# Three heads' F sums of the first row group taken from the shared edge mask, and the kept masks multiplied with G and F at once

## The edit

In the first row group the rest masks of three of the four heads are no longer made. One mask of all edges (512 words a partition, `share_edges`) serves the three heads, and F's sum over all edges less F's sum over the kept edges is the sum over the rest. For this the kept masks of these heads multiply G and F in one matmul of 132 columns; the shared edge mask multiplies F of three heads in one matmul of 198 columns. The fourth head keeps its own rest mask and its 66-column matmuls. An edge is now an fp8 value whose bits, shifted left by two, give the mask a sign, so the kept masks are negative and the edge mask positive; ANDs and XORs become scalar_tensor_tensor instructions that shift too. The second row group computes what it did, with these instructions. Comparison tiles are dealt out anew: in steps 4 to 15 ScalarE has 9 or 10 in turn (before 10) and VectorE one in each odd step; in the second group ScalarE has one less in every fourth step, and GpSimd takes it.

```diff
@@ -21,8 +21,10 @@
     SLOPE, EPS, TINY = 0.2, 1e-5, 1e-37
-    STEEP = 2.0 ** 40
+    STEEP = 2.0 ** 80
     EXPONENT_BITS = 0x7F800000
+    TO_SIGN = 2
+    ABSENT_SIGN = 0x60606060
     LOW = 2.0 ** 11
...
@@ -41,6 +43,7 @@
     G_BANKS = -(-SUMS // PER_BANK)
+    SHARING, SLOTTED = 3, HEADS - 1
     TJ = 512 // (HEADS * HC)
...
@@ -71,13 +74,13 @@
             return FIRST_TILES[k]
-        return 10 if k < QUADS else 9
+        return 9 + k % 2 if k < QUADS else 9 - (k % 4 == 0)
             return FIRST_OWN[k]
-        return 0
+        return (k % 2) * (k < QUADS)
...
@@ -104,12 +107,11 @@
-        G_words = sb("G", [P, JB, HEADS * BC], fp16)
-        G = G_words[:, :, :].rearrange("p j (h s c) -> p j h s c", h=HEADS, s=2)
-        Wh = G_words[:, :, :].bitcast(fp32).rearrange("p j (h c) -> p j h c", h=HEADS)
-        F = sb("F", [P, JB, HEADS, 2, HC], fp16)
+        both = sb("both", [P, 2, JB, HEADS, BC], fp16)
+        G, F = (both[:, t].rearrange("p j h (s c) -> p j h s c", s=2) for t in range(2))
+        Wh = both[:, 0].bitcast(fp32)
         s_rows = sb("s_rows", [P, HEADS, OWN], fp32)
-        edge = sb("edge", [P, NC, IB, CHUNK], i8)
+        edge = sb("edge", [P, NC, IB, CHUNK], fp8)
         edge16 = edge[:, :, :, :].bitcast(bf16)
...
@@ -131,6 +133,7 @@
         zeros = sb("zeros", [P, 2], bf16)
+        no_sign = sb("no_sign", [P, 1], i32)
         d_steep = sb("d_steep", [P, JB, HEADS], fp32)
...
@@ -265,6 +268,20 @@
+        def place(g, t, b, h):
+
+            if g > 0:
+                return place_of(t * SUMS + b * HEADS + h)
+            if h < SLOTTED:
+                return b, (2 * h + t) * BC
+            return (b, 2 * h * BC) if t == 0 else (BANKS - 1, b * BC)
+
+        def pairs_of(b):
+            return psum[:, b * 512:b * 512 + 2 * HEADS * BC].rearrange("p (h t s c) -> p h t s c", h=HEADS, t=2, s=2)
+
+        def by_head(sums):
+            return sums[:, :, :].rearrange("p (b h) c -> p b h c", h=HEADS)
+
         def ratio_of(g):
...
@@ -340,6 +357,7 @@
             nc.gpsimd.memset(zeros[:, :], 0.0)
+            nc.gpsimd.memset(no_sign[:, :], ABSENT_SIGN)
             nc.gpsimd.memset(half_t[:, :, :], -0.5)
...
@@ -398,7 +416,7 @@
                     pool.wait_ge(pool_chain, 1)
-                    nc.gpsimd.tensor_scalar(rden[:, :], sum_G[:, :, D_OUT], TINY, None, ALU.max).then_inc(whole_set, 1)
+                    nc.gpsimd.tensor_scalar(rden[:, :], sum_G[:, :, D_OUT], -TINY, None, ALU.min).then_inc(whole_set, 1)
                 elif part == 2:
...
@@ -545,7 +563,9 @@
             act.wait_ge(ratio_arg_set, 1)
-            nc.scalar.activation(ratio[:, :, :], s_own[:, :, :], ACT.Exp).then_inc(ratio_set, 1)
+            nc.scalar.activation(ratio[:, :, :], s_own[:, :, :], ACT.Exp).then_inc(ratio_raw, 1)
+            act.wait_ge(ratio_raw, 1)
+            nc.scalar.activation(ratio[:, 0:IB, 0:SHARING], ratio[:, 0:IB, 0:SHARING], ACT.Copy, scale=-1.0).then_inc(ratio_set, 1)
...
@@ -620,12 +640,11 @@
                     return
-                dve.wait_ge(transposed, k + 1)
                 if k >= NS:
                     to, s, dd = compare_operands(k, h, u, e)
-                    last = nc.vector.scalar_tensor_tensor(to, s, dd, edgeT_u8[k % NT][:, u, :, e], ALU.add, ALU.min)
+                    last = nc.vector.tensor_scalar(to, s, dd, 0.0, ALU.add, ALU.max)
                 last.then_inc(own_compared, 1)
...
@@ -637,7 +656,23 @@
                 at = kept[:, k % NS, heads, words]
-                nc.vector.tensor_tensor(at, edgeT[k % NT][:, heads, words], at, ALU.bitwise_and).then_inc(step_set, 1)
+                nc.vector.scalar_tensor_tensor(at, edgeT[k % NT][:, heads, words], TO_SIGN, at, ALU.logical_shift_left,
+                                               ALU.bitwise_and).then_inc(step_set, 1)
+
+            def share_edges(k):
+
+                dve.wait_ge(transposed, k + 1)
+                if k >= NL:
+                    dve.wait_ge(rest_done, k - NL + 1)
+                words = edge_bank[k % NT][:, 0:WORDS].bitcast(i32)
+                nc.vector.scalar_tensor_tensor(rest[:, k % NL, 0], words, TO_SIGN, no_sign[:, :].to_broadcast([P, WORDS]),
+                                               ALU.logical_shift_left, ALU.bitwise_and)
+
+            def take_last_heads(k):
+
+                dve.wait_ge(step_set, k + 1)
+                nc.vector.scalar_tensor_tensor(rest[:, k % NL, SHARING:], edgeT[k % NT][:, SHARING:], TO_SIGN,
+                                               kept[:, k % NS, SHARING:], ALU.logical_shift_left, ALU.bitwise_xor).then_inc(rest_set, 1)
...
@@ -645,8 +680,8 @@
                 heads, words = words_of(parts(k)[n])
-                nc.vector.tensor_tensor(rest[:, k % NL, heads, words], kept[:, k % NS, heads, words], edgeT[k % NT][:, heads, words],
-                                        ALU.bitwise_xor).then_inc(rest_set, 1)
+                nc.vector.scalar_tensor_tensor(rest[:, k % NL, heads, words], edgeT[k % NT][:, heads, words], TO_SIGN,
+                                               kept[:, k % NS, heads, words], ALU.logical_shift_left, ALU.bitwise_xor).then_inc(rest_set, 1)
...
@@ -726,6 +761,19 @@
+            def take_pairs(b):
+
+                dve.wait_ge(acc_done, b + 1)
+                if b == BANKS - 1:
+                    last = nc.vector.tensor_reduce(by_head(sum_F)[:, :, SLOTTED],
+                                                   acc[b][:, 0:IB * BC].rearrange("p (b s c) -> p b c s", s=2, c=HC), AX.X, ALU.add)
+                else:
+                    pairs, sums = pairs_of(b), slice(b * HEADS, (b + 1) * HEADS)
+                    nc.vector.tensor_reduce(by_head(sum_F)[:, b, 0:SLOTTED], pairs[:, 0:SLOTTED, 1].rearrange("p h s c -> p h c s"), AX.X, ALU.add)
+                    dve.wait_ge(dve_chain, link(nc.vector.tensor_scalar(sum_G[:, sums], pairs[:, :, 0, 1], 1.0 / LOW, None, ALU.mult)))
+                    last = nc.vector.tensor_tensor(sum_G[:, sums], pairs[:, :, 0, 0], sum_G[:, sums], ALU.add)
+                last.then_inc(acc_taken, 1)
+
             def take_sums(g, b):
...
@@ -756,11 +804,12 @@
                 first_G(m)
+            share_edges(0)
             take_step(0)
                 leave_G(m)
-            take_rest(0)
+            take_last_heads(0)
...
@@ -772,6 +821,8 @@
                     weigh_G(work[0])
+                if 0 < k < QUADS:
+                    share_edges(k)
                 if k > 0:
...
@@ -781,9 +832,11 @@
                     for b in range(BANKS):
-                        take_sums(0, b)
+                        take_pairs(b)
                 own_tiles(k + 1)
-                if k > 0:
+                if 0 < k < QUADS:
+                    take_last_heads(k)
+                elif k > 0:
                     take_rest(k)
...
@@ -806,7 +859,7 @@
             dve.wait_ge(dve_chain, link(nc.vector.tensor_tensor(sum_G[:, :, :], sum_G[:, :, :], sum_F[:, :, :], ALU.add)))
-            dve.wait_ge(dve_chain, link(nc.vector.tensor_scalar(rden[:, :], sum_G[:, :, D_OUT], TINY, None, ALU.max)))
+            dve.wait_ge(dve_chain, link(nc.vector.tensor_scalar(rden[:, :], sum_G[:, :, D_OUT], -TINY, None, ALU.min)))
             dve.wait_ge(dve_chain, link(nc.vector.reciprocal(rden[:, :], rden[:, :])))
...
@@ -910,12 +963,14 @@
-            opened = [0]
+            opened, own_bank_home = [0], acc[3]
                     pe.wait_ge(acc_taken, LATE + (g - 1) * BANKS + b + 1)
+                elif acc[b] is own_bank_home:
+                    pe.wait_ge(ratio_arg_set, 1)
                 nc.tensor.matmul(acc[b][:, USED:USED + 2], identb[:, :], zeros[:, :], start=True, stop=False, skip_group_check=True)
...
@@ -943,22 +998,73 @@
+            def mask(masks, h, u, b, e):
+                return masks[:, h, u, b * P:(b + 1) * P, e]
+
+            def add_kept_pairs(k):
+
+                masks = kept_f8[:, k % NS]
+                for b in range(IB):
+                    if k == 0:
+                        open_bank(0, b)
+                    for h in range(HEADS):
+                        n, col = place(0, 0, b, h)
+                        values = both[:, :, :, h] if h < SHARING else both[:, 0:1, :, h]
+                        for u in range(U):
+                            for e in range(E):
+                                moving = values[:, :, k * QB + u * E + e]
+                                to = acc[n][:, col:col + moving.shape[1] * BC].rearrange("p (t c) -> p t c", c=BC)
+                                last = nc.tensor.matmul(to, mask(masks, h, u, b, e), moving, start=False, stop=False, skip_group_check=True)
+                last.then_inc(step_done, 1)
+
+            def add_edges(k):
+
+                masks = rest_f8[:, k % NL]
+                for b in range(IB):
+                    to = psum[:, b * 512:b * 512 + 2 * SHARING * BC].rearrange("p (h t c) -> p h t c", h=SHARING, t=2)[:, :, 1]
+                    for u in range(U):
```

(42 more changed lines are left out.)

## What the kernel has to compute

```python
def _L0_gnn_ref(h, adj, W, a):             # h = x: 8192 x 128, adj: 8192 x 8192
    N, IN_DIM, OUT_DIM, K = (3072, 128, 32, 4)
    n = h.shape[0]
    Wh = (h @ W.T).reshape(n, K, OUT_DIM).transpose(1, 0, 2)
    a1, a2 = a[:, :OUT_DIM], a[:, OUT_DIM:]
    score_src = jnp.einsum('knd,kd->kn', Wh, a1)[:, :, None]
    score_dst = jnp.einsum('knd,kd->kn', Wh, a2)[:, None, :]
    e = jax.nn.leaky_relu(score_src + score_dst, 0.2)
    e = jnp.where((adj == 0)[None, :, :], -jnp.inf, e)
    alpha = jnp.nan_to_num(jax.nn.softmax(e, axis=-1), nan=0.0)
    h_prime = jnp.einsum('kij,kjd->kid', alpha, Wh)
    return h_prime.transpose(1, 0, 2).reshape(n, K * OUT_DIM)

x = _layernorm(x + _L0_gnn_ref(x, adj, W, a), axis=-1)
```

## Baseline

| what | value |
|---|---|
| time, median of 3 runs | 243.28 us (242.46 to 246.63) |
| profiled execution: its own time, its span on the slowest core | 242.38 us, 240.3 us |
| VectorE busy | 212.7 us (89%), 236 instructions |
| ScalarE busy | 204.4 us (85%) |
| GpSimd busy | 196.2 us (82%) |
| TensorE matmul busy | 193.3 us (80%), 4,574 matmuls |
| granted TensorE clock, 44 to 90, 90 to 136, 154 to 160, 200 to 220 us | 0.78, 0.79, 0.81, 1.00 |
| chain that ended last, shares of the span | TensorE 37%, issue 26%, VectorE 23%, GpSimd 13% |

### One profiled run, no edit

The page is one execution under the profiler, slowest core; times in us unless marked ns, Lnnn a source line. Parts: engine busy times, 40 slices in busy tenths (PEclk is TensorE's granted clock), DMA queues, the critical chain, the costliest instruction groups (busy, mean ns, idle before and its releaser), DMA issues.

```text
span 240.3 us, 10416 instructions; the slowest of 8 cores (234.0 to 240.3 us)
## 1 busy us (share of the span) xinstructions
PE 193.3 (80%) x4574; PEld 184.9 (77%) x4574; DVE 212.7 (89%) x236; ACT 204.4 (85%) x349; POOL 196.2 (82%) x292
## 2 busy tenths in 40 slices
PE   6999984987867795699886876997599569999920
PEld 6699764986857795699786875996599569999920
DVE  1479979999999999999999997999778679999875
ACT  2269989999999999999999999999999999932040
POOL 3349999999999999999994999199968999995000
PEclk9988886688888686788888888888869999999995
DMA  6999999800299089502991795079603960000101
GB/s 105 261 326 229 87 89 87 72 3 3 19 71 81 11 58 79 45 5 19 71 79 18 59 69 55 7 52 70 60 3 35 77 73 3 5 3 5 46 4 44
DMA packets 7101, 14.95 MB, mean 62 GB/s; under 512 B 400, under 2 KB 1808, under 8 KB 7056
## 3 DMA queue, kind: packets, MB, share of 16 engines
q0 software_dynamic: 4752, 8.39, 45.5%
q1 hardware_dynamic: 2304, 5.90, 8.9%
HBM read 38.93 MB, written 0.52 MB: 164 GB/s over the span
## 4 chain that ended last, share of the span: by engine, by line
PE 37%; issue 26%; DVE 23%; POOL 13%; ACT 0%; DVEq 0%; POOLq 0%
PE psum L937 29%; DVE shared L648 9%; POOL kept L428 5%; DVE G L721 4%; DVE G L726 4%; PE psum L871 3%; POOL kept L374 3%; POOL wide_F L381 3%; PE psum L855 2%; POOL F L388 2%; PE psum L846 1%; PE psum L830 1%; DVE sum_F L738 1%; DVE x_part L664 1%; DVE kept L640 1%
## 5 line engine op out<-in xcount | busy, mean ns | idle before, releaser
L506 ACT ACTIVATE kept<-s_rows,d_steep 128x512 uint8<-128x512 f32 x263 | 162.5, 709 | 0.0
L374 POOL TENSOR_SCALAR kept<-s_rows,d_steep 128x512 uint8<-128x512 f32 x185 | 124.5, 685 | 0.1
L937 PE MATMUL psum<-G,kept 128*128 128x66 f16 x2048 | 75.0, 200 | 17.7 <-issue 14.2
L937 PEld LDWEIGHTS psum<-G,kept 128*128 128x128 fp8e4 x2048 | 71.3, 102 | 18.7 <-issue 18.7
L937 PE MATMUL psum<-F,shared 128*128 128x66 f16 x2048 | 76.8, 202 | 6.4 <-issue 6.4
L640 DVE TENSOR_TENSOR kept<-psum,kept 128x2048 int32<-128x2048 int32 (+1 forms) x33 | 73.2, 2218 | 7.7 <-PE psum L871 7.7
L937 PEld LDWEIGHTS psum<-F,shared 128*128 128x128 fp8e4 x2048 | 74.3, 104 | 6.8 <-issue 6.8
L648 DVE TENSOR_TENSOR shared<-kept,psum 128x2048 int32<-128x2048 int32 (+1 forms) x33 | 73.2, 2218 | 0.6
L871 PE MATMUL psum<-identb,edge 128*128 128x128 bf16 x256 | 22.1, 236 | 6.7 <-DVE shared L648 4.8
L428 POOL TENSOR_SCALAR kept<-s_rows,d_steep 128x512 uint8<-128x512 f32 x30 | 20.2, 688 | 7.2 <-DVE s_rows L602 7.1
L871 PEld LDWEIGHTS psum<-identb,edge 128*128 128x128 bf16 x256 | 16.6, 105 | 8.7 <-issue 5.2
(11 more groups left out here) (96 smaller groups left out, 93.3 us busy)
## 6 DMA issues: line engine op xcount, KB each, us to landing
edge<-adj POOLq DMA_DIRECT2D x7, 1024.0 KB, 17.8
shared<-xT SPq DMA_DIRECT2D x7, 512.0 KB, 11.5
edge<-adj POOLq DMA_DIRECT2D x2, 512.0 KB, 17.0
shared<-xT SPq DMA_DIRECT2D x2, 256.0 KB, 5.4
own_xT_sb<-own_xT SPq DMA_DIRECT2D x2, 256.0 KB, 10.3
y<-own_x SPq DMA_DIRECT2D x1, 512.0 KB, 18.2
out<-y SPq DMA_DIRECT2D x1, 256.0 KB, 2.4
out<-y SPq DMA_DIRECT2D x2, 128.0 KB, 1.9
```

Of the source, the lines that this page charges most:

```text
L374: last = nc.gpsimd.tensor_scalar(to, s, 1.0, dd, ALU.mult, ALU.add)
L506: last = nc.scalar.activation(to, s, ACT.Relu, bias=dd)
L937: last = nc.tensor.matmul(acc[n][:, col:col + BC], masks[:, h, u, b * P:(b + 1) * P, e], values[:, q * QB + u * E + e, h].rearrange("p s c ...
```

## A guess before measuring

TensorE was to bound the first row group at 6.5 us a step: sixteen steps from 41 us end at 145 us plus a few us of waits (before 146.7), cancelling VectorE's 8 us; later work stays, so 244 us, range 236 to 250.

## Measured

Slower: a run takes 7.6% more time than it did.

The changed kernel takes 263.63 us (median of 4 runs, 261.96 to 267.02) against 244.95 us for the kernel before in the same comparison. The ratio is 1.0764, with a 95% interval of 1.0642 to 1.0886: slower by about 18.7 us, and outside the range of 236 to 250 us. The profiled span grew from 240.3 to 260.2 us.

A forecast was written before the change was run, and what follows sets the result against it.

The forecast's parts named there:

- the price of a tile on VectorE: VectorE, later steps of the first row group: a comparison tile every second step, estimated at 0.7 us each.
- TensorE's bound: First row group: 11,616 columns a step instead of 8,448 take 5.95 us, with transposes 6.5 us; TensorE becomes the limit.
- what VectorE saved: VectorE, first row group: about 6.0 us a step instead of 6.54, some 8 us less, all lost to TensorE.
- the way to slower: First row group: TensorE's waits for issue come onto the path, 6 us more, about 250 us; chance 0.28.
- The way to faster: First row group: clock rises to 1.00 under a busy TensorE, VectorE's pace counts, about 235 us; chance 0.25.

## Afterwards

### Why the prediction was wrong

**The main cause of the measured outcome.** The changed kernel is slower by 18.7 us because VectorE was given six comparison tiles as tensor_scalar instructions that read and write SBUF, and beside a busy GpSimd such an instruction is held up, at worst until GpSimd stops. GpSimd has comparisons and products queued for many microseconds on end, and the six tiles took 32.0 us instead of about 3, one of them 16.34 us. That one left TensorE idle for 12.95 us. With the same six tiles in a form that reads one operand from PSUM, 0.74 us each, the kernel took 244.42 us; with the tiles given back to ScalarE and GpSimd, 244.09 us; with GpSimd alone made to pause for them, 242.94 us. The kernel before with just these tiles put in took 266.96 us.

The Trainium skill states a rule that fits: its page "SBUF — State Buffer", section "Who interferes with whom", says that GpSimd's one pair of SBUF ports is VectorE's second pair, that a VectorE tensor_scalar in a 2-port mode takes it whole, and that the side which comes second fully blocks. The traces agree as to the block: 16.34 us beside a busy GpSimd, 0.48 us where GpSimd was made to pause. That the tiles ran in such a mode is inferred, from 0.48 us against 0.74 us with an operand in PSUM. By its wording the blocked side waits for an instruction; here VectorE waited through 22 of GpSimd's, from 95.72 to 111.77 us, and got in when GpSimd stopped. At other times it did get in between two: the first tile ended at 69.54 us, after 5.82 us, with GpSimd going on, and the last took 0.51 us amid GpSimd's comparisons, one of which then took 0.87 us instead of 0.69. Why it got in early there and so late at 95.72 us is not shown.

**The step that failed: the price of a tile on VectorE.** The prediction took about 0.7 us for it from another VectorE instruction of the same size, and so 6.0 us for a step. That row was a tensor_tensor from the end of the kernel; the tile's own form, operands and neighbour engine were not looked at. Where nothing holds it, the tile is even cheaper (0.48 to 0.51 us), but the average was 5.3 us. A nearer row of the kernel before would have misled too (tile view: count, then ns: least, median, most):

```profile
L615 DVE TENSOR_SCALAR kept<-psum,d_steep x8: 737/742/743, 15.6 to 28.6; 128x512 uint8<-128x512 f32 x8
```

These early tiles are the same operation, most of them beside a busy GpSimd too, at 0.74 us each; but they read their scores from PSUM, and the six new ones read them from SBUF. With the six new tiles too reading an operand from PSUM, at 0.74 us each and so near the forecast price, the kernel took 244.42 us, and 244 was forecast. That this lies on the path follows from the order of VectorE's queue: the last head's rest mask comes behind the tile, and TensorE's transposes wait for it.

**What held: TensorE's bound.** The forecast scaled TensorE by columns, 0.51 ns a column at a granted clock of 0.81, and got 6.5 us for a step of the first row group. The trace has 6.48 us: 3.79 us for the kept masks, 0.52 for the transposes, 1.63 for the 16 matmuls of 198 columns and 0.54 for those of 66. So what VectorE saved was lost to TensorE, as forecast: without the tiles the kernel took 244.09 us, 0.9973 of the kernel before (0.9920 to 1.0026), and the forecast was 244. In that kernel VectorE waits for TensorE. With the 198-column matmuls left out too, the kernel took 236.6 us; those 7.5 us are the part of the saving that TensorE's columns take away.

**The ways to faster and to slower that it named.** The forecast named TensorE's waits for issue as the way to slower. They did not come: its mask matmuls had 9.0 us of them in the second row group and 2.1 us in the first, where there were 25.5 us in both. What did make it slower, GpSimd holding up VectorE, was not among the ways named. The way to faster was a higher clock. It is real where the clock comes: in one execution without the tiles a core with a mean clock of 0.949 spent 5.54 us on a step and had a span of 229.2 us, while the slowest, at 0.835, had 242.4. The metric counts the slowest.

**The account.** TensorE ended the first row group 18.2 us later than before (164.9 against 146.7 us). Its waits for VectorE there make 15.1 us (12.95, 0.82, 0.25 and 1.10), and the stretch behind the long gap lost 2.2 us more (8.64 us for a step of 6.48), at a granted clock of 0.62 in the mean: 0.50, the level of 1.2 GHz, from 112.70 to 117.20 us, after 12.95 us of idleness. The last 0.9 us is not traced.

### What to carry to other kernels

Before moving a small elementwise instruction onto VectorE, look at which of its operands lie in SBUF and at what GpSimd does at that time: a 0.5 us tensor_scalar with input and output in SBUF can last as long as GpSimd has work queued (16.34 us here). A form that reads one operand from PSUM cost 0.74 us and was never held up; where one and the same instruction has durations that differ by a factor of thirty in the trace, lay the other engines' timelines beside it. And a saving on the engine that sets the pace is worth only what the next engine leaves: here 6.54 us a step became 6.48.

### What the runs showed of the hardware

GpSimd could keep VectorE out through many of its instructions: the tile that began at 95.72 us lay through 22 of them. Three long tiles ended about 0.3 us after GpSimd's last instruction (112.06 after 111.77, 83.38 after 83.09, 107.17 after 106.89). But GpSimd did not keep it out always: the first tile of the changed kernel ended at 69.54 us, 0.3 us after one GpSimd instruction (69.24 us), with the next already queued. A pause of GpSimd of 0.37 us was enough for the tile that ended at 107.17 us.

The granted clock was not one figure for a die: with the tiles given back, cores 0 and 1 of a die ran at 0.845 and 0.835 and cores 2 and 3 of it at 0.927 and 0.949, in one execution. What set them apart was not tried.
